# Two first loads change queues, and two f16 conversions change engines, in an eight-core FHN + attention + FFN kernel

## The diff under test

The feature array `xf` is loaded by ScalarE's queue as its first transfer, and the coupling `ct` by SyncE's queue behind the small array; the two arrays change places. `d_16` is made by VectorE, in two instructions that stand where `c_16` stood, ahead of `v0`. `c_16` is made by ScalarE in one instruction, where `d_16` stood, ahead of the squares. TensorE gets one more dummy matmul between the drive and the first product of the carried p, and its wait for `c_16` moves ahead of that product.

```diff
-WARM = [7, 1, 3]
+WARM = [7, 1, 3, 1]
@@ sync
             sp.dma_start(small[:, :], small_in).then_inc(s["cond_in"], 16)
-            sp.dma_start(xf[:, :, :], x_feat).then_inc(s["xf_in"], 16)
+            sp.dma_start(ct[:, :, :], coupling_t).then_inc(s["ct_in"], 16)
@@ scalar
-            act.dma_start(ct[:, :, :], coupling_t).then_inc(s["ct_in"], 16)
+            act.dma_start(xf[:, :, :], x_feat).then_inc(s["xf_in"], 16)
...
-            act.wait_ge(s["xf_in"], 16)
-            act.wait_ge(s["rate_done"], 2)
-            for c in range(NC):
-                nc.scalar.activation(d_16[:, c, :], xf[:, c, :], ACT.Identity, bias=bias_d[:, c:c + 1]).then_inc(s["d_16_done"], 1)
+            act.wait_ge(s["ct_in"], 16)
+            nc.scalar.activation(c_16[:, :, :], ct[:, :, :], ACT.Copy, scale=SHARE).then_inc(s["c_16_act"], 1)
@@ vector
-            dve.wait_ge(s["ct_in"], 16)
-            nc.vector.tensor_scalar(c_16[:, :, :], ct[:, :, :], SHARE, None, ALU.mult).then_inc(s["c_16_done"], 1)
+            dve.wait_ge(s["rate_done"], 2)
+            dve.wait_ge(s["xf_in"], 16)
+            for c in range(NC):
+                nc.vector.tensor_scalar(d_16[:, c, :], xf[:, c, :], bias_d[:, c:c + 1], None, ALU.add).then_inc(s["d_16_done"], 1)
@@ tensor
             mm(psum[:, 4, 0:N], diag[:, EIGHTH, :], d_16[:, :, :], start=True, stop=False)
+            keep_warm(2, WARM[3])
+            pe.wait_ge(s["c_16_act"], 1)
             pe.wait_ge(s["cp_done"], 1)
             coarse_add(0, MINUS_P, cp[:, 0, :, 1:M + 1])
-            pe.wait_ge(s["c_16_done"], 1)
             pe.wait_ge(s["cth_done"], 1)
```

More of the change, by code:

```diff
@@ L220, in fhn_attention_ffn @@
                  "zeroed consts diags id_done rows_done late_rows t_done np_done kept_done m3_done sel_done "
-                 "cond_done decay_done guess_done starts_done rate_done still_done d_16_done stir_done ramp_done late_diags turn_diag_done c_16_done "
+                 "cond_done decay_done guess_done starts_done rate_done still_done d_16_done stir_done ramp_done late_diags turn_diag_done c_16_act "
                  "cmid_done csq_done cth_done cp_done ccub_done cgrow_done cps_done cadd_done cq_done "
```

## The computation

```python
def _derivative(q, p, drive, coupling, bias):
    i_couple = jnp.tanh(q) @ coupling.T
    dq = q - q ** 3 / 3.0 - p + drive + i_couple + bias
    dp = EPSILON * (q + ALPHA - BETA * p)
# 128 RK4 steps of this from q0 = p0 = cond_2048, driven by x; q after each step is the trace
x = x + attention(layernorm(trace)) @ o_proj + trace   # causal, one head, 256 wide
h = second_attention(x, cond_2048)                     # masked, over the 256 features
x = x + (silu(h @ gate.T) * (h @ up.T)) @ w_down.T
```

## The kernel as it stood

| what | value |
|---|---|
| time, median of 3 runs | 44.12 us (44.08 to 44.15) |
| profiled execution, its own time | 44.49 us |
| its span on the slowest core (core 2) | 42.8 us |
| spans of cores 0 to 7 | 40.9, 42.1, 42.8, 40.9, 41.2, 42.2, 40.7, 40.9 us |
| mean granted TensorE clock, every core | 1.000 |
| busy on core 2: PE, DVE, ACT, POOL | 34.6, 20.9, 20.3, 8.8 us |
| share of the last chain on core 2 | PE 58%, DVE 14%, DMA 9%, ACT 8%, issue 5% |

### Its profile

The page is one execution under the profiler, slowest core; times in us unless marked ns, Lnnn a source line. Parts: engine busy times, 40 slices in busy tenths (PEclk is TensorE's granted clock), DMA queues, the critical chain, the costliest instruction groups (busy, mean ns, idle before and its releaser), DMA issues.

```text
span 42.8 us, 746 instructions; the slowest of 8 cores (40.7 to 42.8 us)
## 1 busy us (share of the span) xinstructions
PE 34.6 (81%) x232; PEld 23.5 (55%) x232; DVE 20.9 (49%) x91; ACT 20.3 (47%) x61; POOL 8.8 (21%) x30
## 2 busy tenths in 40 slices
PE   0699359999799959997699987699698997899510
PEld 0232059982499927772777532673385755888100
DVE  1998936607996777466724032507311033900340
ACT  0976396920699700077243740042989217970000
POOL 4686820230499800001500000000000000000000
PEclk9999999999999999999999999999999999999999
DMA  0072019967998998879699100000000000000012
GB/s 0 3 263 86 23 15 297 293 149 274 173 48 49 258 322 245 291 291 421 276 429 376 54 8 0 0 0 0 0 0 0 0 0 0 0 15 0 0 48 75
DMA packets 1908, 5.11 MB, mean 120 GB/s; under 512 B 352, under 2 KB 1008, under 8 KB 1648
## 3 DMA queue, kind: packets, MB, share of 16 engines
q1 hardware_dynamic: 1760, 4.80, 41.2%
q10 hardware_dynamic: 144, 0.26, 1.6%
HBM read 4.93 MB, written 0.13 MB: 118 GB/s over the span
## 4 chain that ended last, share of the span: by engine, by line
PE 58%; DVE 14%; DMA 9%; ACT 8%; issue 5%; SPq 1%; DVEq 0%
DMA xf<-in_x_feat 9%; PE psum L374 9%; PE psum L343 5%; PE psum L261 4%; PE psum L831 3%; PE psum L277 3%; PE psum L289 3%; PE psum L805 2%; PE psum L785 2%; PE psum L327 2%; PE psum L809 2%; PE psum L320 2%; PE psum L302 2%; ACT d L589 2%; PE psum L351 2%
## 5 line engine op out<-in xcount | busy, mean ns | idle before, releaser
L261 PE MATMUL psum<-stir 128*128 128x512 f16 x23 | 9.2, 488 | 1.5 <-DVE stir L650 1.5
L261 PEld LDWEIGHTS psum<-stir 128*128 128x128 f16 x23 | 2.8, 127 | 3.6 <-issue 1.7
L374 PE MATMUL psum<-w_dn,hid 128*128 128x256 f32 x16 | 3.7, 384 | 0.4 <-DVE hid L488 0.4
L374 PEld LDWEIGHTS psum<-w_dn,hid 128*128 128x128 f32 x16 | 3.0, 190 | 1.0 <-issue 0.6
L785 PE MATMUL psum<-wkt,wqt 128*128 128x256 f32 x8 | 2.3, 393 | 0.0
L387 ACT ACTIVATE log_var<-mv,ln_eps 128x1 f32<-128x1 f32 x1 | 0.3, 296 | 3.8 <-DVE mv L432 3.8
L343 PE MATMUL psum<-w_gu,head 128*32 128x256 f32 x32 | 1.9, 381 | 0.2 <-DVE head L478 0.2
L785 PE MATMUL psum<-wo_sb,wvt 128*128 128x256 f32 x8 | 2.1, 379 | 0.0
L575 ACT ACT_TABLE_LOAD x1 | 1.3, 1283 | 1.2 <-PEq L1032 1.2
L491 DVE TENSOR_TENSOR y<-psum,x 128x256 f32<-128x256 f32 x1 | 0.4, 425 | 2.9 <-PE psum L374 2.9
L495 POOL TENSOR_TENSOR resid<-xt,qtok 128x256 f32<-128x256 f32 x1 | 0.7, 722 | 5.3 <-ACT qtok L393 5.3
(11 more groups left out here) (210 smaller groups left out, 85.5 us busy)
## 6 DMA issues: line engine op xcount, KB each, us to landing
w_gu<-in_w_gate_up_t SPq DMA_DIRECT2D x1, 2048.0 KB, 13.9
w_dn<-in_w_down_t SPq DMA_DIRECT2D x1, 1024.0 KB, 16.0
ct<-in_coupling_t ACTq DMA_DIRECT2D x1, 256.0 KB, 2.9
wqt<-in_wq_t SPq DMA_DIRECT2D x1, 256.0 KB, 3.0
wkt<-in_wk_t SPq DMA_DIRECT2D x1, 256.0 KB, 3.2
wvt<-in_wv_t SPq DMA_DIRECT2D x1, 256.0 KB, 4.6
wo_sb<-in_wo SPq DMA_DIRECT2D x1, 256.0 KB, 5.0
xf<-in_x_feat SPq DMA_DIRECT2D x1, 128.0 KB, 3.7
```

Of the source, the lines that this page charges most:

```text
L261: mm(psum[:, to, :], stir[:, 0:P], stir[:, :], start=True, stop=True)
L374: last = mm(psum[:, Y_BANK, 0:N], hid[:, at, :], w_dn[:, at, :], start=(n == 0 and j == 0), stop=(n == len(GATED_OF) - 1 and j == HALF // ...
```

## Forecast, written ahead of the run

The front was taken as a chain from first loads to fine scan, with TensorE's level separating cores. Up to -1.25 us on slow cores and +0.1 us on others were taken as -0.9 us: 43.2 us, range 42.5 to 44.25.

## Measured

Change in run time: +1.1%.

| what | before | after |
|---|---|---|
| time, median | 44.12 us (44.08 to 44.15) | 44.56 us (44.44 to 44.77) |
| ratio to before | 1 | 1.0106, 95% interval 1.0067 to 1.0144 |
| spans of the profiled execution, cores 0 to 7 | 40.9, 42.1, 42.8, 40.9, 41.2, 42.2, 40.7, 40.9 | 43.0, 43.0, 41.2, 41.5, 40.9, 41.4, 42.1, 41.3 us |
| start of the coupling's f16 conversion | 3.98 to 4.25 us | 4.13 us on core 4, 4.97 to 5.54 us on the other seven |

The kernel became slower by 1.1%. In four executions of the changed kernel the slowest core had a span of 42.7 to 43.0 us, and three of the eight cores were above 42 us in three of them, one in the fourth.

What follows compares the result with a forecast made beforehand.

Steps and rivals of the forecast that it cites:

- the gain that was to pay for it: Slow cores reaching TensorE's upper level before the f32 products: up to -1.25 us there, taken as -0.9 us overall.
- TensorE's level divides the cores, at about 1.25 us: Four f32 products take 1.20 us on core 1, 0.69 us on core 0; fine sum starts at 9.27 against 8.02 us.
- the drives would be ready by the end of the opening dummies: Feature array issued earlier, f16 drives made by VectorE: ready near 4.5 us, just as TensorE's seven opening dummies end.
- the coupling array would land near 4.3 us and the squares of the guess slip by 0.1 us at most: Coupling lands second, ScalarE converts it in 0.7 to 0.8 us; squares and tanh stay near 5.1 us or slip 0.1 us.
- on a core with a late second load the squares stay where they are: ScalarE's squares of the guess: no delay expected where the second load is already late, as on the slowest core.
- the pause in TensorE's stream would go, and most slow cores with it reach the upper level: Pause after the seven opening dummies goes; most slow cores reach the upper level before the f32 products, up to -1.25 us.
- The sum: Whole kernel: up to -1.25 us on slow cores, +0.1 us on others; taken as -0.9 us, giving 43.2 us.
- its strongest way to slower: One core stays low through the fine products; later coupling and dummy add 0.15 us: 44.27 us; chance of slower 0.16.

## Review

### Why the prediction was wrong

It forecast 43.2 us (faster, with a range of 42.5 to 44.25 us), and the kernel took 44.56 us against 44.12 us before. The main cause is the exchange of the two loads: the coupling array landed at 5.0 to 5.5 us on seven of eight cores where the prediction had 4.3 us, and on the two slowest cores the work behind it moved by about 0.9 us, while the gain that was to pay for it did not come.

- **That TensorE's level divides the cores, at about 1.25 us: right.** In the changed kernel the four f32 products took 0.69 us on five cores and 1.20 us on three. Between their start and the fine sum lie 3.44 us on a core that stays at the lower level, and 2.20 us on one at the upper level, before and after alike. Adding a single dummy matmul to the opening of the kernel before took it from 44.11 to 43.12 us (ratio 0.9775, 0.9713 to 0.9838), with no other change. The profile's granted clock reads 1.00 in all of these stretches; the levels are read from the durations. In a run of dummies of 512 columns each one more adds 0.43 us at one level, which is 1.2 GHz, and 0.22 us at the other, 2.4 GHz (one alone reads 0.63 or 0.38 us, and three together took 1.49 us on one core and 0.81 us on another). The Trainium skill, "TensorE: Matmul & The Clock Gate" (What's actually happening), says that the engine starts throttled, that activity releases it, and that the moment of the rise differs from run to run with where the first matmul falls. The trace agrees: with the same program core 6 rose before its extra dummy at 4.80 us, and core 4 was still low when its f32 products began at 5.52 us.

- **That the drives would be ready by the end of the opening dummies: right.** VectorE made them from 3.79 to 4.29 us, and the drive products began at 4.43 us without idle time.

- **That the coupling array would land near 4.3 us and the squares of the guess slip by 0.1 us at most: wrong, and this is the main cause.** Nothing measured stood behind that landing; the nearest was a 128 KB array in the same place, and 256 KB were taken to land as soon. The array landed at 5.5 us on the two slowest cores and near 5.0 to 5.3 us on five others. ScalarE takes its instructions in order and its wait for the coupling stands ahead of the squares, so the squares started at 6.08 instead of 5.09 us on core 1, and the f32 products at 6.69 instead of 5.83 us. The prediction also held that on a core with a late second load the squares stay where they are. Such a core had them at 5.55 us before; the two slowest had them at 6.05 and 6.08 us after. The exchange of the two loads alone, in the kernel before, took 45.68 us (ratio 1.0304, 1.0225 to 1.0383). With the loads put back and everything else changed, the squares were at 5.12 us, and two executions took 43.06 and 43.17 us, about where the prediction had the whole change; the other two took 44.33 and 44.51 us, with one or two cores at 42.6 or 42.7 us.

- **That the pause in TensorE's stream would go, and most slow cores with it reach the upper level: wrong.** The pause before the drive products went, and one of 0.74 us came before the first product of the carried p, where TensorE waits for the f16 coupling; that follows from the same term. Four cores had taken 1.20 us for the f32 products before, and three did after. But the pause is not shown to be what decides: in the changed kernel one core paused 0.79 us and ran them in 0.69 us, and one did not pause and took 1.20 us. What the runs show is that more dummies ahead of them help. With three extra dummies in place of one, and the coupling as late on five cores, no core of the profiled execution took 1.20 us, and the kernel took 43.91 us (ratio 0.9933, 0.9906 to 0.9961).

- **The sum.** A core at the lower level decides both times. The longest span was mostly 42.1 to 42.3 us before and 42.7 to 43.0 us after. That difference of 0.4 to 0.9 us holds the measured 0.44 us, and on core 1 the later coupling alone gives it (0.86 us). The level had been expected to give back 0.9 us of the time and gave nothing. Medians put sizes on the two halves, as an estimate: three dummies in place of one brought 0.65 us (44.56 to 43.91 us), and 43.91 us is 0.8 us above the 43.1 us of the executions with the loads put back and no slow core, which is what the late landing costs with the level out of the way. The prediction named this very case as its strongest way to slower, one core still low plus the delay, but with a delay of 0.15 us, hence 44.27 us, and gave all of slower a chance of 0.16. One thing stays open: with the loads put back a slow core still had 42.6 or 42.7 us, so the new engines or the dummy may cost such a core something too.

Why the second load is late is not settled. With the coupling first on SyncE's queue it landed by 4.5 us on all cores, but the 8 KB behind it then took 3.7 instead of 2.2 us on the slowest core, and 45.18 us came out. The Trainium skill, "DMA: Bandwidth & Descriptors" (Why a DMA increments its semaphore by 16 and not by 1), says that a transfer is spread over up to 16 engines which finish independently, and that its completion counts only when the last is done. The traces fit that: nearly three fifths of the coupling had moved by 4.0 us on core 1, and most of the rest came only between 4.5 and 5.0 us. Which engines were late, and on what, no row shows.

### What to carry to other kernels

The landing time of a load belongs to its place and its size together; measure it, and do not take it from another array's row, above all where an engine that works in order will wait for it ahead of work that does not need it. Where cores with the same program differ by the time of the same matmuls, compare how much matmul work stands ahead of the first long products before looking at the pauses: here a dummy more moved the time by 1 us, and the length of a pause did not sort the cores. A forecast of the slowest of eight cores needs every core out of the bad case: one that stays is the whole time.

### What was not expected of the hardware

- 256 KB issued at 1.19 us behind 8 KB took 2.6 to 4.6 us to land over the runs with the exchanged loads; issued at 0.75 us as the first transfer of ScalarE's queue it took 2.9 to 3.4 us. The spread over cores of one execution is what hurts: its conversion could start at 4.13 us on one core and at 5.54 us on another.
- One dummy matmul of 0.43 us in the opening was worth 2.2% of the kernel before.
